# A transformer chain on one core: ffn1 in one pass, attention1's queries and values rescheduled, ffn3's router turned

**Trace summary.** One profiled execution on the slowest core, in us unless ns is written; L12 is line 12 of the kernel. 1 busy time (PEld: TensorE's weight loads), 2 busy tenths in 40 slices (PEclk: granted clock), 3 DMA queues, 4 the chain that ended last, 5 costly groups with the idle time before them and its releaser, 6 DMA issues. The chain is left out here.

```text
span 1044.6 us, 15937 instructions
## 1 busy us (share of the span) xinstructions
PE 772.0 (74%) x5919; PEld 523.1 (50%) x5919; DVE 754.4 (72%) x1331; ACT 518.0 (50%) x788; POOL 271.5 (26%) x341
## 2 busy tenths in 40 slices
PE   5976646777677746646365999993587885999997
PEld 4762323333333323425253888883132235788886
DVE  5886558888888855949697566446888864688776
ACT  1683348787777842324244444433365562333332
POOL 2000046666666630000100000001677790000000
PEclk9956865555555556758577899997599895899999
DMA  9253504334333420000000000691520002111101
GB/s 318 78 102 61 129 11 81 72 72 77 74 68 73 81 45 0 1 1 1 0 1 0 1 2 1 140 105 50 134 63 3 3 3 62 32 56 51 46 16 41
DMA packets 123836, 56.14 MB, mean 54 GB/s; under 512 B 92656, under 2 KB 119408, under 8 KB 123760
## 3 DMA queue, kind: packets, MB, share of 16 engines
q1 hardware_dynamic: 122544, 54.83, 24.9%
q10 hardware_dynamic: 1216, 0.30, 0.1%
HBM read 26.67 MB, written 7.41 MB: 33 GB/s over the span
## 5 line engine op out<-in xcount | busy, mean ns | idle before, releaser
L945 ACT ACTIVATE a_probs_pair<-banks,a_bias,a_qscale 128x1024 uint8<-128x1024 f32 x128 | 154.5, 1209 | 44.5 <-DVE a_bias L993 39.0
L989 DVE TENSOR_REDUCE a_top<-banks 128x1 f32<-128x1024 f32 x128 | 155.7, 1216 | 14.7 <-PE banks L835 13.9
L814 POOL CAST a_probsT<-a_probs_pairT 128x1024 bf16<-128x1024 uint8 x128 | 130.2, 1040 | 69.7 <-DMA a_probs_pairT<-a_probs_pair 51.6
L835 PE MATMUL banks<-kT,a_qT 48*128 48x512 bf16 x256 | 76.9, 602 | 50.6 <-ACT a_probs_pair L945 50.3
L1939 ACT ACTIVATE a_e<-banks 128x1024 f32<-128x1024 f32 x64 | 65.1, 1025 | 49.8 <-PE banks L1872 48.6
L1795 POOL TENSOR_TENSOR w2T<-a_e 128x512 f32<-128x512 f32 x64 | 80.4, 1272 | 28.7 <-ACT a_e L1939 28.7
L1988 DVE TENSOR_REDUCE a_negtop<-banks 128x4 bf16<-128x1024 f32 x64 | 75.7, 1212 | 16.4 <-PE banks L1860 16.4
L846 PEld LDWEIGHTS banks<-v,a_probsT 128*128 128x128 bf16 x1024 | 37.1, 105 | 64.9 <-issue 40.6
L846 PE MATMUL banks<-v,a_probsT 128*128 128x16 bf16 x1024 | 47.9, 176 | 12.9 <-POOL a_probsT L814 11.4
L2217 DVE SCALAR_TENSOR_TENSOR x<-banks,f_comb,x 128x256 f32<-128x256 f32 x128 | 55.5, 477 | 0.2 <-PE banks L2111 0.2
L2086 PE MATMUL banks<-f_xT_high,f_w_high 128*128 128x512 f32 x136 | 54.4, 400 | 0.4 <-ACT f_score L2133 0.4
(11 more groups left out here) (303 smaller groups left out, 1940.0 us busy)
## 6 DMA issues: line engine op xcount, KB each, us to landing
f_w_raw<-in_L_ffn_experts_gate_up SPq DMA_DIRECT2D x16, 256.0 KB, 2.7
k_parts_dram<-a_kop SPq DMA_DIRECT2D x4, 768.0 KB, 10.6
a_kop<-k_parts_dram SPq DMA_DIRECT2D x2, 1536.0 KB, 23.2
q_parts_dram<-a_parts SPq DMA_DIRECT2D x32, 96.0 KB, 2.0
w2T<-q_parts_dram SPq DMA_DIRECT2D x16, 192.0 KB, 3.5
w2T<-in_L_ffn_w_gating SPq DMA_DIRECT2D x2, 1024.0 KB
f_w_raw<-in_L_ffn_experts_down SPq DMA_DIRECT2D x16, 128.0 KB, 2.7
x<-in_x SPq DMA_DIRECT2D x2, 512.0 KB, 5.2
```

The costliest lines, as they stand in the source:

```text
L814: nc.gpsimd.tensor_copy(aT[:, k % NV, e_, :, :].rearrange("p c q -> p (c q)"), twoT[:, k % NA, :, :].rearrange("p c q -> p (c q)").bitcast(U8)
L835: mm = nc.tensor.matmul(bank[2 * (n % NS) + c][:, :], qT[rows, j % 2, h, :], m.kT[rows, h, :], start=True, stop=True)
L945: nc.scalar.activation(two[:, k % NA, :].bitcast(U8).rearrange("p (n two) -> p n two", two=2)[:, :, u % 2], m.two_banks[place["s", u]][:, ...
L989: nc.vector.tensor_reduce(top[:, at], m.two_banks[place["s", u]][:, :], X, ALU.max, negate=True).then_inc(s_top, 1)
```

**Old kernel.**

- time, median of 3 runs: 1045.14 us (1043.77 to 1046.43)
- the profiled execution: 1046.46 us, its span 1044.6 us
- TensorE busy: 772.0 us (74%)
- VectorE busy: 754.4 us (72%)
- ScalarE busy: 518.0 us (50%)
- GpSimd busy: 271.5 us (26%)
- attention1: about 143 to 385 us
- ffn1, two halves: about 386 to 449 and 449 to 513 us
- ffn3: about 866 us to the end

**Task.**

```python
def _L1_xattn_ref(x, cond, Wq, bq, Wkv, bkv, Wp, bp):      # attention1: 16 heads of 16
    q = (x @ Wq + bq); k, v = split(cond @ Wkv + bkv)
    q = _fq_sym(q * scale, axis=-1); k = _fq_sym(k, axis=-1); v = _fq_sym(v, axis=2)   # to 8 bits
    attn = softmax(q @ k^T)
    attn = _fq_unsigned(attn, axis=-1)                     # to 0..255
    return (attn @ v) @ Wp + bp

def _L1_ffn_ref(x, w_gate, w_up, w_down):                  # ffn1
    gate = bitlinear(x, w_gate); up = bitlinear(x, w_up)   # rows rounded to 8 bits, ternary weights
    intermediate = silu(gate) * up                         # 1024 wide
    return bitlinear(fwht(intermediate), w_down)           # Walsh-Hadamard over 1024, then rounded

def _L3_ffn_ref(x, gate_w, expert_bias, shared..., experts_gate_up, experts_down):   # ffn3
    scores = sigmoid(x @ gate_w)                           # 16 experts
    selected = top_k(scores + expert_bias, 2)              # its two scores normalised to sum 1
    shared = silu(x @ shared_gate_w) * (x @ shared_up_w) @ shared_down_w
    routed = sum_e comb[:, e] * (silu(g_e) * u_e @ experts_down[e])
    return shared + routed
```

**Change tried.** attention1: queries of tile j + 2 are prepared in tile j (two before the first scores); they are transposed by DMA instead of TensorE and ScalarE; the projections are issued in halves in different units; the first five value products of each tile are held back one to three units. ffn1: one pass over eight tiles, with both halves' norm statistics first; the Hadamard product has a 256-wide right side, of two instructions' sums each, which takes one of the three VectorE levels; ScalarE multiplies and adds the rounding constant; the rounded rows, and the second half's input rows, are transposed by DMA; the down product runs three tiles behind. ffn3: the router's weights are the stationary side and 512 tokens the moving one, half by half; the scores are transposed back by TensorE; the selection is done by VectorE after unit 0's hidden rows.

```diff
 # attention1
-    PROJECT, ADD, TURN_X, PROJECT_Q, QUANTISE, SCALE_OUT, TURN_Q, TURN_OUT = 0, 1, 4, 7, 7, 10, (11, 13), 14
-    SCALE_Q = 2
+    TURN_OUT, PROJECT, ADD, TURN_X, TURN_Q, PROJECT_Q, QUANTISE, SCALE_OUT = 0, (2, 3), 5, 7, 8, (10, 11), 13, 10
+    SCALE_Q = 6
+    PAUSE = (3, 2, 2, 1, 1)
...
+                def turn_q(n):
+                    sp.wait_ge(s_qi, n + 1)
+                    if n >= 2:
+                        sp.wait_ge(s_s, H1 * (n - 1))
+                    sp.dma_start_transpose(qT[:, n % 2, :, :], q_int[:, n % 2, :, :, :].rearrange("p h c n -> p (h c n)")).then_inc(s_qT[n % 2], 16)
+                turn_q(0)
+                turn_q(1)
                 for k in range(NU // 2):
...
                     sp.dma_start_transpose(twoT[:, k % NA, :, :], two[:, k % NA, :]).then_inc(s_twoT[k % NA], 16)
+                    if 2 * k % H1 == TURN_Q and 1 <= 2 * k // H1 and 2 * k // H1 + 1 < NT:
+                        turn_q(2 * k // H1 + 1)
...
-                def turn_q(n, i):
...
+                for u in range(NU):
+                    scores(u)
+                    for v in range(u - LAG - max(PAUSE), u - LAG + 1):
+                        if v >= 0 and v + LAG + (PAUSE[v % H1] if v >= H1 and v % H1 < len(PAUSE) else 0) == u:
+                            values(v)
+                    if h == TURN_X and j + 2 < NT:
+                        turn_x(j + 2)
+                    if h in PROJECT_Q and j + 2 < NT:
+                        project_q(j + 2, PROJECT_Q.index(h))
+                    if h == TURN_OUT and j > 1:
+                        turn_out(j - 2)
+                    if h in PROJECT and j > 1:
+                        project(j - 2, PROJECT.index(h))
...
-                def q_copy(n):
 # ffn1, TensorE
                 def hadamard(j):
...
-                    for c in range(NF):
-                        mm = nc.tensor.matmul(bank[6 + c // 4][:, (c % 4) * P:(c % 4 + 1) * P], hT[:, c, :], m.had[:, :],
-                                              start=True, stop=True)
+                    for pair in range(NF // 2):
...
+                        for i in range(2):
+                            mm = nc.tensor.matmul(bank[6 + pair // 2][:, (pair % 2) * 2 * P:(pair % 2 + 1) * 2 * P], hT[:, 2 * pair + i, :],
+                                                  had[:, i, :, :].rearrange("p s n -> p (s n)"), start=(i == 0), stop=(i == 1))
-                def turn_quantised(j):
...
+                for j in range(NT):
                     turn_hidden(j)
+                    if j + 1 < NT:
                         gate_up(j + 1)
+                    if j >= DOWN_LAG:
+                        down(j - DOWN_LAG)
                     hadamard(j)
+                for j in range(NT - DOWN_LAG, NT):
+                    down(j)
 # ffn1, SyncE
+                    sp.dma_start_transpose(hqT[:, j % 2, :, :], hq[:, j % 2, :]).then_inc(s_hqT[j % 2], 16)
 # ffn1, ScalarE
-                def quantised_copy(j):
...
+                def rounded(j):
+                    act.wait_ge(s_inv, j + 1)
+                    nc.scalar.activation(y[2][:, :], y[2][:, :], ACT.Identity, bias=m.rounding[:, 0:1],
+                                         scale=hinv[:, j:j + 1]).then_inc(s_round, 1)
...
+                for j in range(NT):
+                    if j >= 2:
+                        rounded(j - 2)
+                    if j >= 1:
+                        rotated_copy(j - 1)
+                    hidden_copy(j)
+                    if j + 1 < NT:
                         silu(j + 1)
 # ffn1, VectorE
-                    for s in range(3):
+                    for s, done in ((1, s_y1), (2, s_y2)):
...
-                    link(nc.vector.tensor_scalar(y[1][:, :], y[1][:, :], hinv[:, one], ROUND, ALU.mult, ALU.add))
...
+                for j in range(NT):
+                    if j + 1 < NT:
                         hidden(j + 1)
                     if j >= 1:
+                        hidden_quantised(j - 1)
+                    rotated(j)
+                    if j >= DOWN_LAG - 1:
+                        dve.wait_ge(s_scale, j - DOWN_LAG + 2)
+                        residual(j - DOWN_LAG + 1)
+                    down_scale(j)
 # ffn3
-                    ops = [(x[:, k, j * P:(j + 1) * P], w_r[:, k, :]) for k in range(KD) for x in xT.parts]
+                for half in range(HALVES):
+                    pe.wait_ge(s_xl, KD * (half + 1))
+                    ops = [(w_r[:, k, :], x[:, k, half * HTOK:(half + 1) * HTOK]) for k in range(KD) for x in xT.parts]
...
-                pe.wait_ge(s_score, 1)
                 gate_up(0)
+                for half in range(HALVES):
+                    pe.wait_ge(s_scoreT, half + 1)
+                    for j in range(half * HT, (half + 1) * HT):
+                        mm = nc.tensor.transpose(bank[6][:, j * E3:(j + 1) * E3], scoreT[:, j * P:(j + 1) * P], m.ident[0:E3, 0:E3])
+                mm.then_inc(s_turned, 1)
...
+                    if n == 0:
+                        routed()
```

More of the change, by code:

```diff
@@ L755, in attention1 @@
         s_qi = sems("a1_q_repeated")
-        s_qT = sems("a1_qT_psum")
-        s_qT_sb = sems("a1_qT_sbuf")
+        s_qT = [sems(f"a1_qT{i}") for i in range(2)]
         s_s = sems("a1_scores")
@@ L802, in _ @@
                                                 shift[:, half, j:j + 1], ALU.mult, ALU.add).then_inc(norm.s_xn, 1)
-                        if half == j == 0:
-                            scale_q(0)
+                        if half == 0 and j % 2:
+                            scale_q(j // 2)
                     pool.wait_ge(norm.s_xn, HT)
@@ L816, in _, with scores @@
                                           .rearrange("p (n two) -> p n two", two=2)[:, :, e_]).then_inc(s_a, 1)
-                    if h == SCALE_Q and j + 1 < NT:
-                        scale_q(j + 1)
+                    if h == SCALE_Q and j + 2 < NT:
+                        scale_q(j + 2)
             @block.tensor
             def _(pe):
[L822 to L828, removed]
+                def scores(u):
                     h, j = u % H1, u // H1
-                    free_banks(n)
-                    if h % 8 == 0:
-                        pe.wait_ge(s_qT_sb, 2 * j + h // 8 + 1)
+                    if u >= NS:
+                        pe.wait_ge(s_exp, u - NS + 1)
+                    if h == 0:
+                        pe.wait_ge(s_qT[j % 2], 16 * (j // 2 + 1))
                     for c in range(2):
                         rows = slice(c * QROWS, c * QROWS + 3 * N1)
-                        mm = nc.tensor.matmul(bank[2 * (n % NS) + c][:, :], qT[rows, j % 2, h, :],
+                        mm = nc.tensor.matmul(bank[2 * (u % NS) + c][:, :], qT[rows, j % 2, h, :],
                                               m.kT[rows, h, :], start=True, stop=True)
@@ L857, in turn_x, with project_q @@
                     mm.then_inc(s_x_in, 1)
[L859 to L865, removed]
-                def turn_q(n, i):
[L869 to L875, removed]
+                def project_q(n, k):
+                    if k == 0:
+                        pe.wait_ge(s_xT_sb, n + 1)
+                        nc.tensor.matmul(right, m.onesb[0:3 * QUAD, :], m.bq3[0:3 * QUAD, :], start=True, stop=False)
+                    mm = nc.tensor.matmul(right, xT[:, n % 2, k, :], m.w1q[:, k, :], start=False, stop=(k == KD - 1))
+                    if k == KD - 1:
+                        mm.then_inc(s_q, 1)
                 def turn_out(j):
                     pe.wait_ge(s_on, j + 1)
-                    pe.wait_ge(s_qm, min(j + 3, NT))
+                    pe.wait_ge(s_qm, min(j + 4, NT))
                     for k in range(KD):
@@ L883, in turn_out @@
                     mm.then_inc(s_oT, 1)
-                def project(j):
-                    pe.wait_ge(s_oT_sb, KD * (j + 1))
-                    for k in range(KD):
[L889 to L909, removed]
@@ L910, in _, with project @@
-                project(NT - 2)
+                def project(j, k):
+                    if k == 0:
+                        pe.wait_ge(s_oT_sb, KD * (j + 1))
+                    mm = nc.tensor.matmul(right, oT[:, j % 2, k, :], m.w1p[:, k, :], start=(k == 0), stop=(k == KD - 1))
+                    if k == KD - 1:
+                        mm.then_inc(s_proj, 1)
+                for n in range(2):
+                    turn_x(n)
+                    for k in range(KD):
+                        project_q(n, k)
@@ L911, in _ @@
+                turn_out(NT - 2)
+                for k in range(KD):
+                    project(NT - 2, k)
                 for u in range(NU - LAG, NU):
@@ L913, in _ @@
                 turn_out(NT - 1)
-                project(NT - 1)
+                for k in range(KD):
+                    project(NT - 1, k)
             @block.scalar
@@ L1014, in _ @@
                 quantised(0)
+                quantised(1)
                 for u in range(NU):
                     j, h = u // H1, u % H1
```

(193 more changed lines are left out.)

194 lines of the change are left out of this document (75 added, 119 removed).

**Predicted.** The prediction took each stage as bounded differently: attention1 by VectorE, ffn1 by TensorE after the change, ffn3 by router and selection before the down product. Savings of 21, 30 and 5 us led to 989 us, range 964 to 1014.

**Effect.** The edit saved 6.0% of the run time.

The changed kernel takes 981.7 us (median of 4 runs, 981.25 to 982.84) where the kernel before took 1044.45 us beside it (1043.16 to 1046.43). The ratio is 0.9398, with a 95% interval from 0.9386 to 0.9411. The forecast was 989 us in a range of 964 to 1014.

A forecast was written before the change was run, and what follows sets the result against it.

The forecast's parts named there:

- attention1, forecast 21 us: In attention1: tiles fall from 29.32 to 26 us, about 3 us less in each of eight, some 3 us given back.
- less 3 us at the start: In attention1: preparing two query tiles before the first scores and a turn by DMA give back some 3 us.
- The holding of value products: In attention1: values are held back while projections run; named among the changes, with no size of its own.
- ffn1, forecast 30 us: In ffn1: one pass over eight tiles takes 97 us where 127 us are taken now, 30 us less.
- TensorE becomes the bound, at some 8.5 us a tile: In ffn1: Hadamard 4.0 us, gate and up 2.7, rest about 3.2; 8.5 us if the clock stays mostly high.
- VectorE's 6.6 us of work a tile: In ffn1: VectorE's 8.7 us a tile loses 1.4 us of transform passes and 0.75 us of rounding, leaving 6.6.
- Head and tail were put at 29 us: In ffn1: one pass has one head and one tail instead of two, 29 us beside 8 x 8.5 us of tiles.
- VectorE's relief in ffn1: In ffn1: VectorE loses a pair of transform passes, 1.4 us a tile, and the rounding, 0.75 us.
- ffn3, forecast 5 us: In ffn3: new router and selection behind unit 0's products shorten the way to the first down product, 5 us less.
- The stall was foreseen: In ffn3: the selection, moved behind unit 0's products, stalls VectorE later by some 5 us.
- The way to the other side: ffn1's TensorE stays at low clock, about 14.5 us a tile; queries' DMA turns delay probabilities' turns, attention1 gains nothing: about 1060 us.

**Why the prediction was right in its sum, and where its terms were off.**

The forecast was 989 us; the changed kernel takes 981.7, and the one before 1044.5. The main cause of the 62.7 us is ffn1, which lost 40.4 us of 126.1, and in it the single pass: with ffn1 called for two halves again, and all else as changed, the kernel took 1005.4 us, 23.7 more. In that run each half pays a head of 13.9 us, up to its first transpose of hidden rows, and a tail of 20 to 21 us behind its last; the one pass pays them once.

- **attention1, forecast 21 us, 18 measured.** The forecast said that VectorE's waits for TensorE would go and its own work of 24 us a tile would stay, at 26 us a tile. The repeated tile takes 26.42 us with VectorE busy for 24.31. With attention1 as it was, the kernel took 998.7 us, 17.0 more. The sum was 3 us in each of eight tiles, less 3 us at the start. The eight tiles lose 21.7 us and not 24, as the last has no queries to prepare in either kernel and loses nothing. The price at the start is 2.2: the first maximum of scores comes 11.5 us behind the second norm deviation instead of 9.3. The end, behind the last maximum, is 1.4 us longer (15.0 us instead of 13.7), which the forecast had not counted. The holding of value products stood in the forecast without a price: without it the kernel took 990.0 us, so 8.3 of the 17 us hang on it. The trace of that run shows a value product that waits for a bank to be read, and the scores behind it on TensorE wait with it. The Trainium skill, TensorE: Matmul & The Clock Gate, section Part 2: What happens when you issue a matmul, says that matmuls stay in program order; the trace agrees with 10.7 us of such waits in seven tiles.

- **ffn1, forecast 30 us, 40 measured.** This is the mis-sized term. The step "TensorE becomes the bound, at some 8.5 us a tile" was right about the engine and high in its size: four tiles take 28.63 us, 7.16 each, with TensorE busy for 28.60 of it at a granted clock of 1.00. The forecast's terms, 4.0 us for the Hadamard product, 2.7 for gate and up and 3.2 for the rest, add up to 9.9 us; they are times of the kernel before at a mixed clock (0.74 over 50 us of its first half), and 8.5 stood for a clock that is mostly high. From start to start in a tile after, they are 3.6, 1.7 and 1.8 us. It was mainly the clock that was mis-sized: 9.9 us times 0.74 is 7.3 us, an estimate for the same work at 1.00 if its time goes with the clock. VectorE's 6.6 us of work a tile came as 6.5. The 12.5 us that the forecast gave a tile before are those 50 us divided by four, with the tail in them; from one tile's transposes to the next it was 9.5 us. Head and tail were put at 29 us and took 36, 15.1 before the first transpose of hidden rows and 20.8 behind the last. The errors partly cancel, which is luck: 8 x 8.5 + 29 = 97 us were forecast; seven intervals of 7.11 us and 35.9 us of ends make 85.7.

- **VectorE's relief in ffn1.** The forecast took 1.4 us a tile from it for the transform level and 0.75 us for the rounding. With the level put back alone the kernel took 988.9 us, 7.2 more, or 0.9 us a tile. With level and rounding both back it took 988.9 us as well: beside the level, the rounding's move was worth nothing. In four tiles it gave VectorE 2.3 us more work and the tiles 0.8 us more, because VectorE had 2.2 us of waits there, for down products and for ScalarE's copies, and now has 0.6. The tail became 0.9 us shorter: there VectorE had to wait for the rounding, which takes ScalarE 1.24 us and VectorE 0.75. With the level on TensorE, the rounding was not put back alone.

- **What the forecast left out of ffn1.** With halves, level and rounding all undone the kernel took 1011.3 us, and ffn1 still took 10.4 us less than before. By its trace 3.8 us of that rest lie in the two heads. The other 6.6 are left to the rounded rows' way by DMA with the down product three tiles behind: the six intervals between tiles are 12.8 us shorter and the two tails 6.2 us longer, with more of the tiles' work behind the last transposes. In the kernel before, the down product waited on TensorE for ScalarE's copy (1.63 us in one tile), and the next hidden rows behind it. Neither part was undone alone in a run, so this division rests on the traces.

- **ffn3, forecast 5 us, 3.8 measured.** The stall was foreseen and came: the selection holds VectorE from 833.56 to 839.08, and the third down product starts at 842.75, though TensorE had ended the gate and up products ahead of it near 839.2. This term rests on the traces alone; ffn3 was not put back in a run.

The way to the other side, ffn1 at the low clock, did not come: TensorE had no pauses in its tiles, and the granted clock was 1.00. Nor did the queries' turns by DMA hold the value products up: in attention1 they wait 2.0 us for cast probabilities, and waited 11.4 us before. The Trainium skill, TensorE: Matmul & The Clock Gate, section Part 1: The HAM clock gate, says that the clock is throttled by default and that activity releases it; this agrees with ffn1's tiles, 1.00 in the changed kernel against 0.90 with the level put back. With the profile's busy time taken for activity, it does not fit ffn3's router of the kernel before, which is busy for 13.83 of 13.85 us at 0.50; there the measurement decides.

**What to carry to other kernels.**

A stage that is run twice on halves pays its head and tail twice: before its loop is tuned, measure from its start to the first loop product and from the last one to the next stage, and merge the calls if memory allows. Work taken off an engine need not gain its own length: beside the third transform level, a step of 0.75 us moved from VectorE to ScalarE, which needs 1.24 us for it, gained nothing, as VectorE had other waits in the tiles and had to wait for the step itself in the tail. On an engine that works in order, look at which product waits for a buffer, and move it behind those that the bound engine needs.

**What the runs showed of the hardware that I had not expected.**

The router's products kept TensorE without a pause in both kernels, and the clock differed. Before, 64 products with 16 moving columns each were busy for 13.83 of 13.85 us, and the granted clock stayed at 0.50 throughout. This is that window of the kernel before, with the columns of the other windows:

```profile
876.91:890.76 13.85, 13.83 (x64) 13.72 (x64) 0.00 (x0) 0.15 (x1) 0.00 (x0) 0.50 0.01 2
```

After, 16 instructions with 512 moving columns did the same work; the clock was 0.53 in the first 4.83 us and 1.00 in the rest, and the router took 9.3 us:

```profile
815.02:819.85 4.83, 4.83 (x6) 0.84 (x7) 1.05 (x2) 1.26 (x1) 0.00 (x0) 0.53 0.24 81
819.85:824.20 4.35, 4.35 (x11) 0.87 (x9) 0.00 (x0) 0.59 (x1) 0.00 (x0) 1.00 0.00 0
```

An engine that the profile shows busy is thus not always one whose clock rises. Turning the product changed its stationary side, the count of instructions and the time of weight loads (13.72 us before, 1.7 after) together; no run separates which of them the clock went with.
